# A conditioned transformer block: the first score products moved in among the projections of the queries

**Profiler page.** One profiled execution on the slowest core, in us unless ns is written; L12 is line 12 of the kernel. 1 busy time (PEld: TensorE's weight loads), 2 busy tenths in 40 slices (PEclk: granted clock), 3 DMA queues, 4 the chain that ended last, 5 costly groups with the idle time before them and its releaser, 6 DMA issues.

```text
span 276.9 us, 3890 instructions
## 1 busy us (share of the span) xinstructions
PE 249.1 (90%) x1409; PEld 156.1 (56%) x1409; DVE 187.0 (68%) x403; ACT 131.4 (47%) x182; POOL 72.6 (26%) x89
## 2 busy tenths in 40 slices
PE   7899697999999999999599996579999999999970
PEld 2364124434434444442334884569889988988970
DVE  3456996878968998983085077350596869699773
ACT  1253000467756779989379571010671077139100
POOL 0336310101016106741680300860020342041111
PEclk9999855599999999999999997759999999999996
DMA  6889996237813956675742326020000110010111
GB/s 190 251 178 217 216 214 181 105 80 153 279 46 106 205 156 165 133 263 109 199 157 47 111 88 131 21 76 2 0 0 1 40 38 0 2 61 15 55 65 44
DMA packets 19114, 30.46 MB, mean 110 GB/s; under 512 B 3858, under 2 KB 12210, under 8 KB 18961
## 3 DMA queue, kind: packets, MB, share of 16 engines
q1 hardware_dynamic: 18799, 30.08, 42.6%
q10 hardware_dynamic: 290, 0.07, 0.1%
HBM read 15.52 MB, written 6.43 MB: 79 GB/s over the span
## 4 chain that ended last, share of the span: by engine, by line
PE 57%; DVE 17%; DMA 11%; issue 8%; POOL 3%; ACT 1%; SPq 1%; DVEq 0%; POOLq 0%
PE PS L860 12%; PE PS L878 7%; PE PS L867 7%; PE PS L991 6%; DMA r_split<-reciprocals 5%; PE PS L993 5%; PE PS L992 5%; PE PS L820 4%; PE PS L918 4%; DVE hidden_low L1325 4%; DVE nmax L1248 3%; DVE y L1291 3%; POOL r_attn L699 3%; DMA reciprocals<-r_split 3%; DMA r_x<-in_xT 2%
## 5 line engine op out<-in xcount | busy, mean ns | idle before, releaser
L1248 DVE TENSOR_REDUCE nmax<-PS 128x2 f32<-128x512 f32 x128 | 80.3, 684 | 10.2 <-PE PS L860 10.0
L1093 ACT ACTIVATE r_x<-PS 128x1024 f32<-128x1024 f32 x64 | 62.7, 1026 | 27.6 <-PE PS L867 26.8
L860 PE MATMUL PS<-kst,r_qst 97*128 97x256 bf16 x256 | 49.8, 305 | 3.6 <-DVE nmax L1248 3.4
L860 PEld LDWEIGHTS PS<-kst,r_qst 97*128 97x128 bf16 x256 | 22.0, 103 | 47.5 <-DVE nmax L1248 33.2
L991 PE MATMUL PS<-w_high,hidden_high 128*128 128x256 f32 x128 | 38.6, 301 | 3.3 <-DVE hidden_low L1325 3.3
L867 PE MATMUL PS<-r_qst,kst 100*128 100x512 bf16 x128 | 39.4, 395 | 0.7 <-issue 0.5
L1126 ACT ACTIVATE hidden<-PS,b1s 128x512 f32<-128x512 f32 x32 | 22.1, 692 | 34.2 <-PE PS L993 32.0
L992 PE MATMUL PS<-w_low,hidden_high 128*128 128x256 f32 x128 | 37.3, 291 | 0.0
L993 PE MATMUL PS<-w_high,hidden_low 128*128 128x256 f32 x128 | 37.2, 291 | 0.0
L878 PE MATMUL PS<-r_x,vaug 128*32 128x512 f32 x256 | 35.2, 616 | 0.0
L1325 DVE TENSOR_TENSOR hidden_low<-hidden,hidden_high 128x512 fp32r<-128x512 f32 x32 | 23.4, 737 | 15.8 <-ACT hidden_high L1127 15.1
(11 more groups left out here) (79 smaller groups left out, 296.9 us busy)
## 6 DMA issues: line engine op xcount, KB each, us to landing
r_qst<-r_split SPq DMA_DIRECT2D x24, 256.0 KB, 6.0
attention_rows<-r_ots SPq DMA_DIRECT2D x8, 512.0 KB, 3.2
r_x<-in_xT SPq DMA_DIRECT2D x4, 512.0 KB, 7.4
r_split<-attention_rows SPq DMA_DIRECT2D x4, 512.0 KB
r_split<-reciprocals SPq DMA_DIRECT2D x4, 512.0 KB
x_block<-in_x SPq DMA_DIRECT2D x4, 512.0 KB, 8.7
kst<-r_split SPq DMA_DIRECT2D x12, 128.0 KB, 7.3
r_attn<-in_wa SPq DMA_DIRECT2D x1, 1536.0 KB, 8.0
```

Of the source, the lines that this page charges most:

```text
L860: return nc.tensor.matmul(bank, at_head(qst[0:MAX_ROW, :, P * tile:P * (tile + 1)], 16 * b + 4 * g + i), at_head(kst[0:MAX_ROW, :, b, :], ...
L1093: nc.scalar.activation(probs[:, k % 4, :, :], PS[:, 2 * slot_:2 * slot_ + 2, :], ACT.Exp, scale=float(D) ** -0.5).then_inc(signal, 1)
L1248: nc.vector.tensor_reduce(nmax[:, u % 2, 2 * pr:2 * pr + 2, qt], PS[:, 4 + n % 3, :].rearrange("p (i t) -> p i t", i=2), AX.X, ALU.max, ne ...
```

**Starting point.**

- median of three runs: 277.96 us
- the profiled execution's own time: 278.34 us
- its span in the trace: 276.9 us
- TensorE matmuls busy: 249.1 us (90%)
- VectorE busy: 187.0 us (68%)
- ScalarE busy: 131.4 us (47%)
- GpSimd busy: 72.6 us (26%)
- row maxima on VectorE (128 instructions): 80.3 us
- scores for the maxima on TensorE (256 matmuls): 49.8 us

**Task.**

```python
ada = silu(c @ ada1_w + ada1_b) @ ada2_w + ada2_b          # (2, 6*256)
shift_msa, scale_msa, gate_msa, shift_mlp, scale_mlp, gate_mlp = split(ada, 6)
q, k, v = heads(x @ qkv_w)
scores = where(node_mask, q @ k.T * 16**-0.5, -inf)
attn_out = softmax(scores) @ v @ proj_w + proj_b
x = x + gate_msa * (layernorm(attn_out) * (1 + scale_msa) + shift_msa)
mlp_out = gelu(x @ fc1_w + fc1_b, exact) @ fc2_w + fc2_b
x = x + gate_mlp * (layernorm(mlp_out) * (1 + scale_mlp) + shift_mlp)
```

**Modification.** The queries' first item pair is stacked in two halves of 512 tokens, each with a signal of its own (`q_half` for the first, the old one for the second), and the keys' first stack stands between them. The last four projections (items 8 to 11) no longer come before all uses: six uses come first, and then each item has uses between its two contraction steps and after it. The first layer of the modulation (`ada1`) comes before item 11 instead of after all items, its sum and its activation stand at two places of the order, and the flag that selects the path is read by TensorE, ScalarE and VectorE ahead of this stretch instead of after it. Three DMAs of the third query stack move behind the first stack of maxima. The number of uses ahead of the first chunk stays 26.

```diff
--- before.py
+++ after.py
@@ -266,14 +267,15 @@
 
 
 
-        ORDER = [("item", 8, 0), ("item", 9, 0), ("item", 10, 0), ("item", 11, 0), ("uses", LEAD_USES - 4), ("ada1",), ("uses", 4)]
-
-        def walk(on_item, on_ada1, on_use):
+        ORDER = [("uses", 6), ("item", 8, 5), ("uses", 5), ("item", 9, 3), ("uses", 2), ("item", 10, 2), ("ada1",),
+                 ("uses", 1), ("sum",), ("item", 11, 1), ("silu",), ("uses", 1)]
+
+        def walk(on_item, on_use, **others):
 
             used = 0
             for what, *arg in ORDER:
-                if what == "ada1":
-                    on_ada1()
+                if what in ("ada1", "sum", "silu"):
+                    others.get(what, nothing)()
                     continue
                 for _ in range(arg[-1]):
                     on_use(used)
@@ -504,6 +507,12 @@
                     sp.dma_start(qst[n:ONE_ROW:PRODUCTS, H * b + HC * c:H * b + HC * (c + 1), :],
                                  qsp[:, (2 * b + c) % 3, Q_PARTS[n], :]).then_inc(q_dma[2 * b + c], 16)
 
+            def stack_q_half(half, signal):
+                sp.wait_ge(lo_done, SPLITS.index(("q", 0, 0, half)) + 1)
+                at = slice(BLK * half, BLK * (half + 1))
+                for n in range(PRODUCTS):
+                    sp.dma_start(qst[n:ONE_ROW:PRODUCTS, 0:HC, at], qsp[:, 0, Q_PARTS[n], at]).then_inc(signal, 16)
+
             def k_rows(c, signal):
                 for n, part in enumerate(K_PARTS):
                     sp.dma_start(kst[n:ONE_ROW:PRODUCTS, HC * c:HC * (c + 1), :, :],
@@ -513,14 +522,14 @@
                 sp.wait_ge(lo_done, SPLITS.index(("k", c)) + 1)
                 k_rows(c, k_dma[c])
 
-            stack_q(0, 0, range(PRODUCTS))
+            stack_q_half(0, q_half)
             stack_k(0)
+            stack_q_half(1, q_dma[0])
+            stack_q(0, 1, range(PRODUCTS))
             sp.dma_start(cTs[:, :, :], cT.rearrange("(k p) b -> p k b", p=P)).then_inc(ada_loaded, 16)
             sp.dma_start(wa1s[:, :, :], wa1.rearrange("(k p) n -> p k n", p=P)).then_inc(ada_loaded, 16)
             sp.dma_start(ba1s[:, :], ba1).then_inc(ada_loaded, 16)
-            stack_q(0, 1, range(PRODUCTS))
             stack_k(1)
-            stack_q(1, 0, range(3))
 
             def load_modulation():
                 sp.dma_start(wa2s[:, :, :], wa2.rearrange("(k p) n -> p k n", p=P)).then_inc(ada2_loaded, 16)
@@ -604,7 +613,7 @@
                 sp.reg_load(r, flag[0:1, 0:1])
                 with sp.If_eq(r, 0):
                     stack_maxima(0)
-                    stack_q(1, 0, range(3, PRODUCTS))
+                    stack_q(1, 0, range(PRODUCTS))
                     load_w1()
                     stack_maxima(1)
                     stack_q(1, 1, range(PRODUCTS))
@@ -898,8 +907,13 @@
                     last = ada2(u, 4 + n % 3)
                 else:
                     qt, pr = rest_
+                    if u == 0 and qt == 0 and pr == 0:
+                        pe.wait_ge(q_half, N_Q)
+                    if u == 0 and qt == QT // 2 and pr == 0:
+                        pe.wait_ge(q_dma[0], N_Q)
                     if u % 2 == 0 and qt == 0 and pr == 0:
-                        pe.wait_ge(q_dma[u // 2], N_Q)
+                        if u:
+                            pe.wait_ge(q_dma[u // 2], N_Q)
                         if u < 4:
                             pe.wait_ge(k_dma[u // 2], 16 * len(K_PARTS))
                     for i in range(2):
@@ -970,10 +984,14 @@
 
             for n in range(8):
                 item(n)
+            flag_of_pe = ctx.enter_context(nc.tensor.register("pe_flag"))
+            pe.wait_ge(consts, 5)
+            pe.reg_load(flag_of_pe, flag[0:1, 0:1])
             used = 0
             for what, *arg in ORDER:
-                if what == "ada1":
-                    ada1()
+                if what in ("ada1", "sum", "silu"):
+                    if what == "ada1":
+                        ada1()
                     continue
                 run = range(used, used + arg[-1])
                 used += arg[-1]
@@ -1036,23 +1054,20 @@
                         project(t + 2)
                     fc2(t, range(2, 4))
 
-            with nc.tensor.register("pe_flag") as r:
-                pe.wait_ge(consts, 5)
-                pe.reg_load(r, flag[0:1, 0:1])
-                with pe.If_eq(r, 0):
-                    for g in range(0, STEPS, 2):
-                        chunk_pair(g)
-                    transpose_x1(0, 0)
-                    products(STEPS - 2)
...
@@ -1077,6 +1092,7 @@
                     return
                 act.wait_ge(proj_done, SPLITS.index(it) + 1)
                 if it[:3] == ("q", 1, 1):
+                    act.wait_ge(q_half, N_Q)
                     act.wait_ge(q_dma[0], N_Q)
                 nc.scalar.copy(parts_of(it)[:, 0, :], PS[:, bank_of[it], :]).then_inc(hi_done, 1)
 
@@ -1087,7 +1103,10 @@
             from_bank(0)
             for n in range(1, 8):
                 from_bank(n)
-            walk(from_bank, silu_exp, nothing)
+            flag_of_act = ctx.enter_context(nc.scalar.register("act_flag"))
+            act.wait_ge(consts, 5)
+            act.reg_load(flag_of_act, flag[0:1, 0:1])
+            walk(from_bank, nothing, sum=silu_exp)
 
             def exps(slot_, k, signal):
                 nc.scalar.activation(probs[:, k % 4, :, :], PS[:, 2 * slot_:2 * slot_ + 2, :], ACT.Exp,
@@ -1213,13 +1229,14 @@
                 dve.wait_ge(rest_done, n + 1)
                 nc.vector.tensor_copy(parts[:, 1, :], rest[:, n % 2, :]).then_inc(mid_done, 1)
 
-            def silu():
-
+            def ada1_sum():
                 dve.wait_ge(ada1_done, 1)
                 dve.wait_ge(ada_loaded, 16 * 3)
                 step(nc.vector.tensor_tensor(sil[:, 0, :].rearrange("p (k b) -> p k b", b=NB),
                                              PS[:, 7, 0:KC * NB].rearrange("p (k b) -> p k b", b=NB),
                                              ba1s[:, :, None].to_broadcast([P, KC, NB]), ALU.add))
+
+            def silu():
                 dve.wait_ge(sil_exp, 1)
                 step(nc.vector.tensor_scalar_add(sil[:, 1, :], sil[:, 1, :], 1.0))
                 step(nc.vector.reciprocal(sil[:, 1, :], sil[:, 1, :]))
@@ -1255,7 +1272,10 @@
                     masks()
                 if n == 3:
                     set_flag()
-            walk(lambda n: rest_of(SPLITS.index(ITEMS[n])), silu, read_use)
+            flag_of_dve = ctx.enter_context(nc.vector.register("dve_flag"))
+            dve.wait_ge(consts, 5)
+            dve.reg_load(flag_of_dve, flag[0:1, 0:1])
+            walk(lambda n: rest_of(SPLITS.index(ITEMS[n])), read_use, sum=ada1_sum, silu=silu)
 
 
             def mm_out(half, t, i):
```

More of the change, by code:

```diff
@@ L181, in cond_block @@
         v_evac = sem("v_evac")
+        q_half = sem("q_half")
         q_dma, k_dma = [sem(f"q_dma{i}") for i in range(4)], [sem(f"k_dma{i}") for i in range(2)]
@@ L682, in _ @@
                 low_parts(n)
-            walk(lambda n: low_parts(SPLITS.index(ITEMS[n])), nothing,
+            walk(lambda n: low_parts(SPLITS.index(ITEMS[n])),
                  lambda n: split(0) if USES[n] == ("scores", 0, QT - 1, 1) else None)
@@ L1037, in blocks @@
                     fc2(t, range(2, 4))
-            with nc.tensor.register("pe_flag") as r:
-                pe.wait_ge(consts, 5)
-                pe.reg_load(r, flag[0:1, 0:1])
-                with pe.If_eq(r, 0):
-                    for g in range(0, STEPS, 2):
-                        chunk_pair(g)
-                    transpose_x1(0, 0)
-                    products(STEPS - 2)
[L1047 to L1055, removed]
+            with pe.If_eq(flag_of_pe, 0):
+                for g in range(0, STEPS, 2):
+                    chunk_pair(g)
+                transpose_x1(0, 0)
+                products(STEPS - 2)
+                transpose_x1(0, 1)
+                blocks()
+            with pe.If_ne(flag_of_pe, 0):
+                general_pe(pe, ada2, scores, scores_T, with_v)
+                for tile in range(4):
+                    project_tile(0, tile)
+                for c in range(KC):
+                    transpose_x1(0, c)
+                blocks()
         @block.scalar
@@ L1131, in features @@
                         x1T_out(t + 1, c)
[L1133 to L1172, removed]
@@ new lines, in _ @@
+            with act.If_eq(flag_of_act, 0):
+                for g in range(STEPS):
+                    act.wait_ge(st_done, g + 1)
+                    if g >= 4:
+                        act.wait_ge(pv_done, (g - 4) // 2 + 1)
+                    exps(g % 2, g, exp_done)
+                    if g % 4 == 1 and g > 1:
+                        rows_out(g // 4 - 1)
+                    if g % 2 and 0 <= (g - WEIGHTS_AT) // 2 < 8:
+                        high_weights((g - WEIGHTS_AT) // 2)
+                x1T_out(0, 0)
+                rows_out(STEPS // 4 - 1)
+                x1T_out(0, 1)
+                warm_up()
```

(44 more changed lines are left out.)

**After the run.** The edit cost 1.6% of the run time.

In the first comparison the changed kernel took 282.89 us (median of four executions, 281.36 to 284.20) against 278.06 us before (four executions, 277.83 to 282.54): a ratio of 1.0156 with a 95% interval of 1.0105 to 1.0207, so slower by 1.6%. The ratios leave out executions more than 1.5% above the fastest of the same kernel; the medians are over all executions. The profiled execution took 282.58 us, its span is 281.1 us (276.9 before).

A forecast was written before the change was run, and what follows sets the result against it. VectorE sets the pace from the first score products, 0.60 us per maximum. Start gain 5.7, splits 4.5, waits 2, flag 0.5 and modulation 2 saved: about 2 us earlier; with clock perhaps 1, netted minus 2.2: 275.8 us, range 271.8 to 279.6.

The forecast's parts named there:

- a sum that stopped at the first chunk: First stage: everything later follows from when the transposed scores begin (47.02 us before), estimated about 2 us earlier.
- The start of the score products: First stage on TensorE: products begin when the keys land, near 22.5 us instead of 28.2, a gain of 5.7 us.
- The keys' copies: Ahead of the score products: the keys go out about 2 us earlier, the first half of the queries near 10.9, not 13.8.
- The splits on VectorE: Between the row maxima: four splits of 1.1 us each, formerly hidden beside the projections, now cost 4.5 us.
- some 2 us of waits: At the four moved splits: each waits for its projection and ScalarE's copy, some 2 us in all.
- The modulation's gap: Among the row maxima: the modulation's round trips leave the path, saving about 2 us.
- The clock in the first stage: TensorE, half clock from 32.7 to 56.6 us: fuller work may restore it sooner, first chunks gaining perhaps 1 us.
- The strongest way to the other side: Clock falls before the first moved projection, stays down; TensorE limits, transposed scores near 51, kernel about 281 us; no separate chance.

**Why the prediction was wrong.**

**What was forecast.** 275.8 us, 2.2 us faster: an earlier start of the score products, mostly but not wholly eaten by work that moves onto VectorE, and about 1 us more from TensorE's clock. (The terms add up to 1.7 us, and to 2.7 with the clock's; the 2.2 lies between without a reason given.) Measured were 282.89 us against 278.06, outside the range and on the other side.

**The main cause.** Of the 4.2 us between the two profiled executions, 2.85 us are TensorE's clock falling to half, 1.2 GHz, in a 3.0 us wait ahead of the first attention projection, 90 us behind the change: its 16 matmuls took 6.54 us instead of 3.69. Another 1.1 us were lost ahead of it, by the transpose of the fourth unit's maxima (83.20 against 82.15). With twelve idle matmuls in that wait the projection took 3.69 us in both profiled executions, and on one chip the changed kernel went from 280.50 us (six executions, 276.84 to 285.74) to 278.94 (twelve, 277.19 to 281.79), level with the kernel before there (279.43 us, ratio 1.0027, 0.9986 to 1.0068), while without them it stood at 1.0117 (1.0034 to 1.0201). The fall is not fixed to the change. One profiled execution of the changed kernel kept the clock across a 2.31 us wait and took 276.84 us, less than any of the four of the kernel before in the first comparison; and with the projections put back ahead of the score products the clock fell at the end of a 2.80 us wait, and the 16 matmuls took 5.38 us. For the kernel before it is inferred only: with the same matmuls ten executions lay between 277.85 and 280.20 us, where 15 of 31 without them on that chip were over 280.2. The mean granted clock recorded with each of the ten executions of the changed kernel goes with the time: 0.953 at 276.84 us, 0.936 to 0.947 from 280.29 to 282.58, 0.924 to 0.930 from 283.21 up. The Trainium skill, "TensorE: Matmul & The Clock Gate", section "What's actually happening", says that the window by which the clock is set is free-running and does not reset when a kernel starts. The traces fit this, though none shows the window itself: waits of 2.31 and 2.99 us left the clock up, waits of 2.80 and 3.01 us brought it down.

**The failed step: a sum that stopped at the first chunk.** The prediction held that everything later follows from the moment at which the transposed scores begin, and so priced only the first 57 us. That moment was to come about 2 us earlier; it came 0.10 us later, and the end 4.2 us later. It was not even the right mark for its own stage: when the transposed scores began, VectorE was further behind than before, with the 25th maximum starting at 48.80 that had been done by 47.67.

**The start of the score products, mis-sized.** Forecast was a gain of 5.7 us, to 22.5; measured 3.0, to 25.18. The keys' copies were issued from 16.38 to 20.15, 1.5 to 1.8 us earlier and so about as estimated, but TensorE then stood 3.27 us waiting for their landing, a copy taking 5.1 us (median) from issue. VectorE, which takes the maxima, began 4.4 us earlier (25.59 against 30.01).

**The splits on VectorE: right in kind.** The forecast of 4.5 us for four splits and some 2 us of waits nearly holds: a split took 1.08 us from 33.57 to 34.65, the four together took 3.9 us ahead of the transposed scores, and the waits that the trace names, from 0.16 to 1.05 us, add up to about 2.5 us. The modulation's gap of 2.35 us (from 42.84 to 45.19 before) did leave this stretch, though its last operations only moved behind it (47.44 to 48.77). But the stretch from the first maximum to the transposed scores grew from 17.0 to 21.5 us, as much as the start had gained. With seven eighths of the four subtractions left out, 0.23 us each instead of 0.69, the stretch took 20.5 us against 21.7 in an execution with the clock down over nearly the same part of it, and the kernel took 277.86 us instead of 280.16 on the same chip. With the projections put back ahead of the score products, and the rest of the change kept, it took 277.09 us; both with the idle matmuls in. So VectorE's splits lie on the path of this stage, and on that chip undoing the interleaving gained. How much of these gains of 2.3 and 3.1 us is VectorE, and how much the clock, which differed between the profiled executions, was not separated. Without the idle matmuls the latter test was inconclusive (278.94 us, ratio 0.9961, 0.9908 to 1.0014).

**The clock in the first stage: no gain.** About 1 us was forecast for the first chunks. The clock fell at 27.2 us, came back at 30.6 under the moved projections, fell again at 51.1 and returned at 57.9, later than before (56.6). These times follow from the two-microsecond windows that hold each change. The full clock from 31 to 51 brought the transposed scores no earlier. What the return is worth shows behind them: in four profiled executions of the changed order it came at 54.7, 55.8, 57.9 and 59.3 us, and the fourth unit's transpose at 80.84, 81.97, 83.20 and 84.17, with the kernel before in between (56.6 and 82.15). So the 1.1 us lost here is not a fixed price of the new order: one execution of it was 1.3 us ahead at that mark. As the transposed scores also began at different times, from 46.14 to 48.17, how much of this is the clock's doing is not shown.

**A new wait, not foreseen.** The modulation's last product on VectorE, 0.16 us before, took 0.93 us: it ran to 48.77 beside GpSimd's low part, which ran from 47.60 to 48.75. VectorE's next maxima started at 48.80. The Trainium skill, "SBUF — State Buffer", section "Who interferes with whom", says that a VectorE instruction with two SBUF inputs contends with a GpSimd instruction that reads SBUF. The trace agrees, and in both kernels with the projections put back first, where GpSimd was done by then, the product again took 0.16 us.

**The strongest way to the other side.** It was named as the clock falling to half before the first moved projection and staying down, with the transposed scores near 51 and 281 us. The clock did fall there, but it returned, and they began at 47.12; the time was near by luck, the mechanism another.

**What stays open.** Whether the new order makes the fall at the projection likelier: over 280.2 us were 9 of 10 executions of the changed kernel and 22 of 58 of the kernel before, but only single executions have a trace. And the change's own cost with the clock held at the projection: 0.8 us in the means of ten executions (279.86 and 279.03), within their spread. With the matmuls the changed kernel still spread from 277.12 to 282.43 us; the execution profiled at 281.84 had the projection at full clock and was already 2.0 us behind the kernel before at the fourth unit (84.17).

**What to carry to other kernels.**

A projection moved among other work moves its whole chain: count what follows it on the engine that sets the pace, here 1.1 us of VectorE each, before counting the idle time of TensorE that it fills. Look along the whole trace for waits that leave TensorE's clock at the edge, as a small shift can bring it down far behind a change; idle matmuls in such a wait keep that one fall out, but not those elsewhere (the kernel before narrowed from 8.2 to 2.4 us, the changed one still spread over 5.3). Where executions of one program differ by 8 us, four of each do not size an effect of 2 us, and one trace of each does not place it: the same mark of the same order lay anywhere from 80.84 to 84.17 us.

**What the runs showed of the hardware.**

The kernel before, on one core, spread from 275.92 to 284.15 us over 31 executions on one chip, and with the clock held across one 3 us wait from 277.85 to 280.20 over ten. Full and half clock of the same 16 matmuls differed by 2.85 us, and by the windows that fall lasted until 143.2 us, nearly to the projection's end. In the kernel before TensorE ran at half clock from 32.7 to 56.6 us. Up to the transposed scores at 47.0 that cost almost nothing, as VectorE took 0.60 us per use at either clock; behind them it was 10.3 us from the first chunk of transposed scores to the fifth (47.02 to 57.30), and 8.7 us (46.12 to 54.77) in the run with the shortened subtractions, which had the full clock there.
